# Denominators of a cross-attention softmax: the eighth row of probabilities moved from TensorE to GpSimd's running sum

### Which function is being tuned?

```python
Q = (query @ Wq).reshape(b, q_len, G, Hpg, dh)         # G = 4 groups, Hpg = 4 heads each, dh = 32
K = (key @ Wk).reshape(b, kv_len, G, dh)
V = (value @ Wv).reshape(b, kv_len, G, dh)
Q = Q / math.sqrt(dh)
scores = jnp.einsum('bqghd,bkgd->bghqk', Q, K)
scores = scores + m * rel[None, None, None]
scores = jnp.where(mask[:, None, None, None, :], scores, neg)
w = jax.nn.softmax(scores, axis=-1)
out = jnp.einsum('bghqk,bkgd->bqghd', w, V)
return out.reshape(b, q_len, G * Hpg * dh) @ Wo
```

### What was edited?

GpSimd adds all eight rows (14 additions per head group instead of 12), except in the last head group, where nothing changes. The denominators of a head group are one piece in slot 7: four heads' matmuls on `acc`, with none on row 7 except in the last head group. The ring's slots of row 7 are released by GpSimd's addition instead of by the denominators.

```diff
-PIECES = {"T": 1, "K": 4, "Q": 4, "V": 4, "ext": 1, "den": 2, "out": 4}
+PIECES = {"T": 1, "K": 4, "Q": 4, "V": 4, "ext": 1, "den": 1, "out": 4}
@@ cross_period
-        put(("den", i - 1), 6, 7)
+        put(("den", i - 1), 7)
@@ cross_attention
-        ADDS = 2 * (KVT - 2)
+        ADDS = 2 * (KVT - 1)
@@ gpsimd
-                for kt in range(1, KVT - 1 if i < GROUPS - 1 else LAST_SUMMED):
+                for kt in range(1, KVT if i < GROUPS - 1 else LAST_SUMMED):
@@ scalar, exps
-                    if kt == KVT - 1:
-                        act.wait_ge(job_done, JOB["den", of] + 1)
-                    else:
-                        act.wait_ge(summed, ADDS * of + 2 * (max(kt, 1) - 1) + p + 1)
+                    act.wait_ge(summed, ADDS * of + 2 * (max(kt, 1) - 1) + p + 1)
@@ tensor, work
                 elif kind == "den":
                     of = job[1]
-                    if piece == 0:
-                        pe.wait_ge(summed, ADDS * (of + 1) if of < GROUPS - 1 else ADDS * of + 2 * (LAST_SUMMED - 1))
+                    alone = range(KVT if of < GROUPS - 1 else LAST_SUMMED, KVT)
+                    pe.wait_ge(summed, ADDS * (of + 1) if of < GROUPS - 1 else ADDS * of + 2 * (LAST_SUMMED - 1))
+                    for j in range(HPG):
+                        i = nc.tensor.matmul(to[DH * j:DH * j + DH, :], ones[:], acc[:, j, :], start=True, stop=not alone)
+                    if alone:
+                        pe.wait_ge(exp_done, SLOTS * (of + 1))
+                    for kt in alone:
                         for j in range(HPG):
-                            i = nc.tensor.matmul(to[DH * j:DH * j + DH, :], ones[:], acc[:, j, :], start=True, stop=False)
-                    else:
-                        pe.wait_ge(exp_done, SLOTS * (of + 1))
-                        for kt in range(KVT - 1 if of < GROUPS - 1 else LAST_SUMMED, KVT):
-                            for j in range(HPG):
-                                i = nc.tensor.matmul(to[DH * j:DH * j + DH, :], ones[:], exp_tile(SLOTS * of + HPG * kt + j),
-                                                     start=False, stop=kt == KVT - 1)
+                            i = nc.tensor.matmul(to[DH * j:DH * j + DH, :], ones[:], exp_tile(SLOTS * of + HPG * kt + j),
+                                                 start=False, stop=kt == KVT - 1)
```

### Where does the old version spend its time?

The page is one execution under the profiler, slowest core; times in us unless marked ns, Lnnn a source line. Parts: engine busy times, 40 slices in busy tenths (PEclk is TensorE's granted clock), DMA queues, the critical chain, the costliest instruction groups (busy, mean ns, idle before and its releaser), DMA issues. The chain is left out here.

```text
span 1394.4 us, 15101 instructions
## 1 busy us (share of the span) xinstructions
PE 1200.9 (86%) x5394; PEld 598.8 (43%) x5426; DVE 859.3 (62%) x1075; ACT 623.5 (45%) x1048; POOL 687.4 (49%) x390
## 2 busy tenths in 40 slices
PE   6989797855889999999999999989857888888875
PEld 2434343322534454444544445434214554554553
DVE  0758587872746566665567655655066776776762
ACT  0243223221255545465544655536423555556644
POOL 1010010100168877676787766677615645645652
PEclk9999798977899999999999999999978999999997
DMA  9465152415130111101130010140020000000000
GB/s 333 141 257 186 37 196 99 165 45 122 35 95 24 46 36 47 50 24 47 35 95 24 24 39 20 35 143 2 1 65 0 9 16 16 8 16 16 8 16 23
DMA packets 43736, 90.53 MB, mean 65 GB/s; under 512 B 6328, under 2 KB 22588, under 8 KB 43088
## 3 DMA queue, kind: packets, MB, share of 16 engines
q1 hardware_dynamic: 33904, 53.88, 13.3%
q0 software_dynamic: 6048, 32.25, 6.3%
q10 hardware_dynamic: 3712, 3.48, 0.7%
HBM read 59.15 MB, written 12.47 MB: 51 GB/s over the span
## 5 line engine op out<-in xcount | busy, mean ns | idle before, releaser
L966 DVE TENSOR_REDUCE c_mx<-c_ps_mx 128x1 f32<-128x1024 f32 x256 | 305.3, 1213 | 182.4 <-PE c_ps_mx L886 180.8
L787 ACT ACTIVATE c_probs<-c_ps_s 128x512 f32<-128x512 f32 x512 | 295.2, 599 | 267.8 <-PE c_ps_s L897 255.4
L736 POOL TENSOR_TENSOR c_acc<-c_acc,c_probs 128x1024 f32<-128x1024 f32 x156 | 365.7, 2379 | 9.7 <-ACT c_probs L787 8.9
L897 PE MATMUL c_ps_s<-c_q,c_k 128*128 128x512 f32 x512 | 276.2, 561 | 27.5 <-DMA c_q<-c_top 14.7
L278 PE MATMUL a_ps_qkv<-a_w_qkv,a_xT 128*128 128x512 f32 x384 | 179.1, 628 | 15.2 <-DMA a_xT<-in_xT_t 8.1
L897 PEld LDWEIGHTS c_ps_s<-c_q,c_k 128*128 128x128 f32 x512 | 94.4, 190 | 199.4 <-ACT c_probs L787 127.9
L886 PE MATMUL c_ps_mx<-c_k,c_q 101*128 101x512 f32 x512 | 169.1, 412 | 11.1 <-DMA c_q<-c_q_lo 9.5
L736 POOL TENSOR_TENSOR c_acc<-c_probs 128x1024 f32<-128x1024 f32 x32 | 75.3, 2378 | 207.9 <-PE c_ps_job L859 149.4
L910 PE MATMUL c_ps_pv<-c_probs,c_v 128*32 128x512 f32 x1024 | 138.1, 612 | 0.9 <-ACT c_probs L787 0.9
L278 PEld LDWEIGHTS a_ps_qkv<-a_w_qkv,a_xT 128*128 128x128 f32 x384 | 77.1, 203 | 113.2 <-issue 96.3
L886 PEld LDWEIGHTS c_ps_mx<-c_k,c_q 101*128 101x128 f32 x512 | 97.5, 195 | 49.9 <-issue 17.8
(11 more groups left out here) (161 smaller groups left out, 1736.5 us busy)
## 6 DMA issues: line engine op xcount, KB each, us to landing
a_w_raw<-in_w_ffn POOLq DMA_DIRECT2D x32, 768.0 KB, 6.3
ctxT<-in_ctxT SPq DMA_DIRECT2D x4, 2048.0 KB, 9.1
c_q<-c_q_hi SPq DMA_DIRECT2D x128, 64.0 KB
w_quantized<-a_w_ints POOLq DMA_DIRECT2D x18, 384.0 KB, 2.8
c_k<-c_k_hi SPq DMA_DIRECT2D x32, 128.0 KB
c_q<-c_q_lo SPq DMA_DIRECT2D x64, 64.0 KB
out<-f_res SPq DMA_DIRECT2D x16, 256.0 KB, 2.0
a_w_qkv<-in_w_qkv SPq DMA_DIRECT2D x3, 1024.0 KB, 11.5
```

The source lines that it names most:

```text
L736: nc.gpsimd.tensor_tensor(to, old, pair_tile(n), ALU.add).then_inc(summed, 1)
L787: nc.scalar.activation(exp_tile(n), ps_s[n % 2][:], ACT.Exp).then_inc(exp_done, 1)
L897: nc.tensor.matmul(ps_s[n % 2][:], k[:, g, kt * P:(kt + 1) * P], q[:, g, j, :], start=True, stop=True).then_inc(s_done, 1)
L966: nc.vector.tensor_reduce(out=mx[:, i % 2, m:m + 1], in_=ps_mx[m % 2][:], axis=AX.X, op=ALU.max).then_inc(mx_taken, 1)
```

### How fast was the old version?

| | |
|---|---|
| median of 3 runs | 1395.22 us (1392.93 to 1395.46) |
| profiled execution | 1396.24 us, span of its records 1394.4 us |
| TensorE matmul busy | 1200.9 us, 86% of the span |
| VectorE busy | 859.3 us, 62% |
| GpSimd busy | 687.4 us, 49% |
| ScalarE busy | 623.5 us, 45% |
| GpSimd additions into `acc` | 188 of 2.38 us each, from 378.5 to 1001 us |
| denominator matmuls | 128 on `acc`, 144 on rows of probabilities, 128*32 tiles |

### Faster or slower?

New time over old: 0.9924, so faster.

The changed kernel takes 1383.17 us (median of 6 runs) against 1392.97 us for the kernel before (6 runs): ratio 0.9924, 95% interval 0.9912 to 0.9937, so about 10 us faster. The profiled execution took 1384.62 us with a span of 1382.8 us.

What follows compares the result with a forecast made beforehand. TensorE was taken to bound the stretch in which the change acts, busy 39.96 of 41 us per head group. The terms -15.0 + 0.65 + 4.1 = -10.2 us led from 1395.2 to 1385 us, range 1379 to 1391.

Steps and rivals of the forecast that it cites:

- 15 groups of matmuls that leave TensorE: Second denominator piece, eight passes holding TensorE 1.00 us, leaves the path in 15 of 16 head groups: 15.0 us less.
- GpSimd's additions free where it has room: Two more GpSimd additions per head group, 4.70 us a pair, cost nothing where its wait, usually 10.09 us, has room.
- two delays: Periods ending at 456.76 and 981.19 (last full group), where GpSimd's old wait is too short: 0.65 and 4.1 us more.
- 1.2 us of denominators: After GpSimd's additions the denominator may start: about 0.2 us to hand over and 1.0 us of matmuls.
- the old wait: GpSimd's wait for the denominator at a period's end: usually 10.09 us, but 6.25 and 2.82 in two periods.
- The strongest contrary case: Later waits for exponentials, maxima and tops transfer absorb TensorE's saving while both delays stay: 1400 us; slower given chance 0.04.

### Why was the prediction right, and where its terms were off?

The forecast was 1385 us with a range of 1379 to 1391 from three terms: 15 groups of matmuls that leave TensorE, at 1.00 us each; GpSimd's additions free where it has room; and two delays, of 0.65 and 4.1 us, where it has none. The kernel took 1383.17 us against 1392.97. The direction, the cause and the places of the delays were right; two sizes were off, in opposite directions. The forecast started from 1395.2 us, the median of the first 3 runs of the kernel before; 6 runs gave 1392.97 and 17 runs 1394.16. A period is, here and below, the time from GpSimd's first addition in one head group to that in the next; there are 15. Six of them are alike (40.41 to 40.49 us before) and are called ordinary, and the last full one ends where the 16th head group's additions begin.

**The main cause.** TensorE bounds the cross-attention (in an ordinary head group of the changed kernel it is busy for 38.4 of 39.4 us), and the change takes one of two groups of denominator matmuls from it in each of 15 head groups. With the matmuls dropped, and with no additions on GpSimd in their place, the kernel took 1376.5 us, ratio 0.9875: the whole saving reached the end. With the additions made and TensorE's matmuls kept, it took 1397.2 us, ratio 1.0023 (0.9924 for the whole change). The gain is TensorE's time; GpSimd's part is only a cost.

**The saving was put too low.** The prediction took the time that one group of column-tiled matmuls holds TensorE, 1.00 us. Between the trace before and that with the matmuls dropped, the stretch from GpSimd's first addition to the first small operation of the cross-attention's last norm went from 639.08 to 621.15 us: 17.9 us, not 15.0. The step that failed is the pricing by the group's own rows alone: an ordinary period gave 1.15 to 1.19 us. On the timeline, from the start of the maxima ahead of the first group to the start of the scores behind the second, the two separate groups with what stands between take 3.46 us, merged ones 3.11, and one group 2.26. In these timelines two passes of the maxima take 0.56 to 0.57 us from start to start where a denominator group follows and 0.47 where a score follows; a score takes 0.34 us to the next start behind such a group and 0.23 behind maxima. So some 0.10 us ahead of the group and 0.11 behind it go with the group, and its own rows do not show them: 0.99 + 0.10 + 0.11 = 1.20 us.

With the two groups merged in one slot, no matmul removed, the kernel took 1388.0 us instead of 1394.2 (ratio 0.9959), and the same stretch 633.46 us, 5.6 less. The remaining 12.3 us are the matmuls. About half of what the whole change gained was thus to be had without GpSimd (5.6 of 11.0 us in the traces, 6.2 of 11.0 by the medians).

Not all of the 17.9 us can be put down to the matmuls themselves. In the one period in which the feed-forward weights are loaded TensorE waits for transfers, and that period took 46.91 us before and 44.65 with the matmuls dropped, 2.26 less and 1.1 more than an ordinary period gives. In both traces the wait is alike (4.75 and 4.58 us), but the low clock behind it lasts longer before: a mean of 0.59 granted over 7.6 us, against 0.57 over 4. Whether this repeats from one execution to the next was not tested. The same period holds 1.57 of the 5.6 us of the merged groups; with an ordinary saving in it their share would be 4.4 of 10.5 us.

The Trainium skill, "TensorEngine Tiling (Array Packing)", section "Key Properties", states that a change of tiling mode drains TensorE. The trace is in keeping with it, as 128*32 and 128*128 matmuls alternate once less per period when the groups are merged, and an ordinary period is 0.34 us shorter; the drain itself is in no row. Whether the drain or a weight load that is no longer hidden makes up those 0.34 us was not separated.

**The additions were free in 13 of 15 periods, as predicted.** With the additions alone, ordinary periods stayed at 40.44 to 40.47 us against 40.41 to 40.49, and VectorE's maxima at 1213 ns. GpSimd's wait for the denominators, 10.09 us in an ordinary head group, paid for them: 4.22 us of it are left in the changed kernel.

**The two delays were in the right places and too small.** The changed kernel's second period is 1.02 us longer than with the additions left out, and its last full one 5.27 us, where 0.65 and 4.1 were expected. The prediction set the two further additions and 1.2 us of denominators (4.7 + 1.2) against the old wait less 1.00 us. Part of the miss is the saving again: with the matmuls dropped these periods are 1.23 and 1.24 us shorter, not 1.00. Another part is the way from GpSimd's last addition to its next: 1.38 us in the second period, and 1.39 in the last without the part that the clock adds, not 1.2. In the last period there is a third part, which the sum put at nothing: the clock. TensorE's timeline of the changed kernel there:

```profile
962.74 0.40 PE L894 MATMUL c_ps_s<-c_q,c_k 128*128 128x512 f32 x1
967.48 1.93 PE L851 MATMUL c_ps_job<-c_acc,c_ones 128*32 128x512 f32 x8 [4.34 <-POOL c_acc L736]
```

and stretches of it (start:end, length, busy times of PE, PEld, DVE, ACT, POOL, then the granted clock):

```profile
963.00:967.50 4.50, 0.16 (x5) 0.05 (x5) 0.00 (x0) 1.02 (x2) 4.33 (x2) 0.83 0.00 0
967.50:970.00 2.50, 2.50 (x10) 0.68 (x10) 0.00 (x0) 0.53 (x1) 0.42 (x1) 0.50 0.00 0
```

TensorE waited for 4.34 us, and the eight passes behind the wait ran at 0.50 of the full clock, that is 1.2 GHz: 1.93 us instead of 1.07. GpSimd's next additions wait for just these passes, so this is 0.86 us of the period. The trace before already had such a place, behind a wait for a transfer, where eight passes took 1.94 us:

```profile
936.43 0.79 PE L897 MATMUL c_ps_s<-c_q,c_k 128*128 128x512 f32 x1 [4.75 <-DMA c_q<-c_top]
...
939.29 1.94 PE L910 MATMUL c_ps_pv<-c_probs,c_v 128*32 128x512 f32 x8
```

A delay of this size on TensorE was to be priced with it. When the eighth row of the last full head group alone was given back to TensorE, that period fell from 36.14 to 31.72 us and the kernel took 1378.8 us, so this wait is real loss and not given back later.

**The sum.** In the traces: -5.6 us (pieces merged), -12.3 us (matmuls gone), +6.9 us (additions, 6.3 of them in the two periods named) make -11.0 us, the difference of the two profiled executions in the cross-attention. Each step is one trace against another. The prediction had -15.0 + 4.75 = -10.2 us: a saving 2.9 us too small and a cost some 2 us too small. That the total lies so near the measured one is in part luck: the two errors offset each other. The strongest contrary case, a saving absorbed by waits for exponentials, maxima and transfers, did not occur: with the matmuls dropped, ordinary periods went from 40.41 to 40.49 us down to 39.24 to 39.32.

### What carries over to other kernels?

When work moves from the bounding engine to one with idle time, look at the idle time of the receiver in each period, not on average: here 13 periods had 9 us or more, and the two with 6.25 and 2.82 us cost 6.3 us of the 17.9 saved. The last, light period wanted a split of its own: with it the kernel took 1378.8 us instead of 1383.2. Price a small group of matmuls of another tile shape with the gaps that it opens at both ends, and try first whether such groups can be put next to each other: that needed no other engine and gave about half as much as the whole change.

### What did the runs show of the hardware?

- A group of eight 128*32 passes that stands alone between 128*128 and 101*128 matmuls costs TensorE about 0.34 us more than the same passes right behind others of their shape (ordinary periods of 40.41 to 40.49 us against 40.08 to 40.15).
- One wait of 4.34 us on a TensorE that had been busy at the full clock was followed by a stretch at 0.50 of it. A wait of 3.08 us, in the kernel with the additions alone, was followed by one too: the granted clock was 1.00 up to 982 us and 0.50 from 982 to 985, and eight passes took 1.22 us, the next eight of their kind 1.94.
- GpSimd busy for 34 of 39.4 us with 128x1024 fp32 additions, instead of 29.4 of 40.5, had no measurable effect on VectorE's reductions of the maxima (1213 ns before, 1212 after).
